# A graph network on one core: the final norm and feed-forward joined to the last stage, the residual sum kept on chip

### What does this kernel compute?

```python
h = jnp.maximum(_layernorm(x, axis=-1), 0.0)
x = x + _L2_gnn_ref(h, edge_index, node_vec1, ...)     # 4 blocks: norm, attention, norm, feed-forward
h = jnp.maximum(_layernorm(x, axis=-1), 0.0)
x = x + _L3_gnn_ref(h, edge_index, ...)

def _L3_gnn_ref(x, ...):
    enc = x
    for l in range(2):                                 # L = 2, 8 heads of 64
        q = (x @ Wq[l] + bq[l]); k = (x @ Wk[l] + bk[l]); v = (x @ Wv[l] + bv[l])
        agg = attention over the edges (q at dst, k and v at src)
        x = agg + (x @ Ws[l] + bs[l]) + enc
    x = layer_norm(x, ln_g, ln_b)
    x = jax.nn.relu(x @ W1 + b1) @ W2 + b2 + x         # W1 512x1024, W2 1024x512
    x = layer_norm(x, ln_g, ln_b)
    return x + enc
```

### What was edited?

The residual is no longer spilled and loaded again: once a tile of the normalised input has been transposed, VectorE adds it to the residual tile in place, so that `res` holds x + enc. GpSimd's padding of the low parts of q moves to VectorE and to an earlier step, its padding of the transposed probabilities to a later step. One more projection tile stands ahead of the first transpose. The rows of the final norm are loaded in the first layer of the last stage, the second half of W2 gets a buffer of its own (`w3`). Two of the pieces of W2's first half are split between the last heads, the other ones behind them. The final part no longer is a block of its own. Its first norm is done by VectorE from PSUM in two passes, the second norm in two passes, of which the last one adds the residual; ScalarE writes the ReLU into PSUM and the high part from there.

```diff
-    last_steps += ["p0.0", "p0.1", "p1", "e0", "p2", "e1", "p3", "e2", "v0", "p4", "e3", "v1", "v2", "e4", "v3", "v4"]
+    last_steps += ["p0.0", "p0.1", "p1", "p2", "e0", "p3", "e1", "p4", "e2", "v0", "e3", "v1", "e4", "v2", "v3", "v4"]
...
+    w_raw.append(sb("w3_raw", "p", [128, C, D], FP32, C * D * 4))
+    w.append(pair("w3", "p", [128, C, D]))
...
-        for t in range(TILES):
-            if t == TILES - 1:
-                last_jobs.wait_filled(sp, f"p{t}")
-                load_w(sp, 2, "L3_gnn_Wk", 0, s_wl3)
-            last_jobs.wait_drained(sp, f"p{t}")
-            sp.dma_start(x_spill[:, t, :], res[:, t, :]).then_inc(s_sp, 16)
-        sp.wait_ge(s_sp, 16 * TILES)
-        last_jobs.wait_filled(sp, f"e{TILES - 1}")
-        sp.dma_start(res[:], xe[:]).then_inc(s_h, 16)
+        last_jobs.wait_filled(sp, f"p{TILES - 1}")
+        load_w(sp, 2, "L3_gnn_Wk", 0, s_wl3)
...
-                jobs.wait_filled(pool, f"n2_{TILES - 1}", at)
-                pool.wait_ge(s_pad, 1)
-                for n, (even, odd) in enumerate(ql):
-                    pool.memset(even[64:128, :].bitcast(FP32), 0.0).then_inc(s_qpad, 1)
-                    pool.wait_ge(s_qpad, 2 * n + 1)
-                    pool.memset(odd[0:64, :].bitcast(FP32), 0.0).then_inc(s_qpad, 1)
-                    pool.wait_ge(s_qpad, 2 * n + 2)
                 pool.wait_ge(s_wl3[0], 16)
                 split_weights(pool, steps, 0, s_wsp3[0])
...
                 split_weights(pool, steps, 2, s_wsp3[2])
-                pool.wait_ge(s_h, 16)
-                for part in pt:
-                    pool.memset(part[:, :, N:W].bitcast(FP32), 0.0).then_inc(s_ptpad, 1)
...
+                    if not more and name == f_order[0]:
+                        for even, odd in ql:
+                            dve.memset(even[64:128, :].bitcast(FP32), 0.0).then_inc(s_qpad, 1)
+                            dve.memset(odd[0:64, :].bitcast(FP32), 0.0).then_inc(s_qpad, 1)
...
                         e_lo(dve, t)
+                        dve.wait_ge(s_hn, t + 1)
+                        dve.tensor_tensor(res[:, t, :], res[:, t, :], xe[:, t, :], ALU.add).then_inc(s_sum, 1)
...
-        for name in ("N0", "e0", "N1", "e1", "N2", "e2", "N3", "v0", "e3", "N4", "v1", "v2", "e4", "v3", "v4"):
+        for name in ("N0", "N1", "e0", "N2", "e1", "N3", "e2", "N4", "e3", "v0", "e4", "v1", "v2", "v3", "v4"):
...
+            sp.wait_ge(s_vd3, it * TILES + TILES)
             if more:
-                sp.wait_ge(s_vd3, it * TILES + TILES)
+                load_row3(sp, 1, row(a["L3_gnn_ln_g"]))
+                load_row3(sp, 2, row(a["L3_gnn_ln_b"]))
                 load_row3(sp, 0, block_of("L3_gnn_bv", it + 1).to_broadcast([R, D]))
+            else:
+                load_row3(sp, 0, row(a["L3_gnn_b2"]))
...
                 load_half(sp, 0, a["L3_gnn_W2"][0:D, :])
+                jobs.wait_filled(sp, f"pv{HEADS3 - 1}")
+                load_half(sp, 3, a["L3_gnn_W2"][D:2 * D, :])
...
+    left = LAYER_POOL[LAYER_POOL.index(f"scale:s{HEADS3 - 1}_{TILES - 1}") + 1:]
+    left.sort(key=lambda op: "qkv".index(op[2]))
...
+                if it + 1 == LAYERS and op in left:
+                    continue
...
+                    if it == 0 and u == 3:
+                        pool.wait_ge(s_sum, TILES)
+                        last_jobs.wait_filled(pool, f"e{TILES - 1}")
+                        for part in pt:
+                            pool.memset(part[:, :, N:W].bitcast(FP32), 0.0).then_inc(s_ptpad, 1)
...
+    final_steps = [f"n{t}.0" for t in range(C)] + [f"n{t}.1" for t in range(C)]
+    final_steps += ["a0", "n4", "a1", "a2", "f0.0", "f1.0", "a3", "f2.0", "-", "-", "a4", "f0.1", "f1.1", "f2.1", "-"]
+    final_steps += [f"f{c}" for c in range(3, F)] + ["p0.0", "p0.1"] + [f"p{t}" for t in range(1, TILES)]
...
+    def final_pool(pool):
...
+        for op in left:
+            if op[2] == "q":
+                layer_split(pool, steps, LAYERS - 1, op)
+        for t in range(TILES):
+            rstd_of(t, t)
+        for op in left:
+            if op[2] != "q":
+                layer_split(pool, steps, LAYERS - 1, op)
+        pool.wait_ge(s_wl3[3], 16)
+        split_weights(pool, steps, 3, s_wsp3[3])
+        pool.wait_ge(s_row3[0], 16 * (LAYERS + 1))
+        for t in range(TILES):
+            final_jobs.wait_filled(pool, f"a{t}")
+            pool.tensor_tensor(nrm[:, t, :], nrm[:, t, :], rows[0][:], ALU.add).then_inc(z_nb, 1)
+            pool.tensor_tensor(res[:, t, :], res[:, t, :], rows[2][:], ALU.add).then_inc(z_xs, 1)
+        for t in range(TILES):
+            rstd_of(t, TILES + t)
...
+    def final_dve(dve):
...
+        for t in range(TILES):
+            s = final_jobs.wait_filled(dve, f"n{t}")
+            own(dve)
+            dve_stats(dve, steps, t, ps[s][0:R, 0:D], z_st)
+            if t > 0:
+                first_shift(t - 1)
+            first_norm(t)
+            if t > 1:
+                lo_t(t - 2)
+        first_shift(TILES - 1)
+        lo_t(TILES - 2)
+        lo_t(TILES - 1)
+        for c in range(F):
+            s = final_jobs.at[f"f{c}"][0]
+            dve.wait_ge(z_fh, c + 1)
+            dve.tensor_tensor(halves(ut[1][:, c, :]), wide(s), halves(ut[0][:, c, :]).bitcast(FP32),
+                              ALU.subtract).then_inc(final_jobs.drained[s], 1)
+        for t in range(TILES):
+            s = final_jobs.wait_filled(dve, f"p{t}")
+            dve.wait_ge(z_nb, t + 1)
+            dve.tensor_tensor(nrm[:, t, :], ps[s][0:R, 0:D], nrm[:, t, :], ALU.add).then_inc(final_jobs.drained[s], 1)
+            final_jobs.wait_drained(dve, f"p{t}")
+            dve_stats(dve, steps, t, nrm[:, t, :], z_st)
+            dve.wait_ge(z_st, TILES + t + 1)
+            if t >= 2:
+                dve.wait_ge(z_o, t - 1)
+            dve.scalar_tensor_tensor(out=yg[:, t % 2, :], in0=nrm[:, t, :], scalar=mv[:, t, 0:1], in1=rows[1][:],
+                                     op0=ALU.subtract, op1=ALU.mult).then_inc(z_y, 1)
+            dve.wait_ge(z_y, TILES + t + 1)
+            dve.wait_ge(z_xs, t + 1)
+            dve.wait_ge(z_rs, TILES + t + 1)
+            dve.scalar_tensor_tensor(out=res[:, t, :], in0=yg[:, t % 2, :], scalar=rstd[:, t:t + 1], in1=res[:, t, :],
+                                     op0=ALU.mult, op1=ALU.add).then_inc(z_o, 1)
...
         def _(pe):
             middle_pe(pe)
             layers_pe(pe)
...
-    with nc.Block() as block:
...
+            final_pe(pe)
```

More of the change, by code:

```diff
@@ L1178, in build @@
     y0 = sb("y0", "p", [R, 2, D])
-    s_xin, s_sp, s_h = sem("m_x_added"), sem("sum_spilled"), sem("h_copied")
+    s_xin, s_sum = sem("m_x_added"), sem("h_added")
     s_x, s_mask = sem("x_loaded_again"), sem("mask_loaded")
-    s_wl3 = [sem(f"l3_w{n}_loaded") for n in range(3)]
-    s_wsp3 = [sem(f"l3_w{n}_split") for n in range(3)]
+    s_wl3 = [sem(f"l3_w{n}_loaded") for n in range(4)]
+    s_wsp3 = [sem(f"l3_w{n}_split") for n in range(4)]
+    w_raw.append(sb("w3_raw", "p", [128, C, D], FP32, C * D * 4))
+    w.append(pair("w3", "p", [128, C, D]))
     hi_order = [n[3:] for n in LOOP_ACT if n[:3] == "hi:" and n[3] != "f"]
@@ L1727, in layers_sp, with layer_split @@
                 load_half(sp, 0, a["L3_gnn_W2"][0:D, :])
+                jobs.wait_filled(sp, f"pv{HEADS3 - 1}")
+                load_half(sp, 3, a["L3_gnn_W2"][D:2 * D, :])
+    def layer_split(pool, steps, it, op):
+        n, ready = {"w": (0, it * 32 + 32), "q": (1, it * 16 + 32), "k": (2, it * 16 + 32), "v": (0, it * 32 + 48)}[op[2]]
+        pool.wait_ge(s_wl3[n], ready)
+        split_weights(pool, steps, n, s_wsp3[n], [int(op[3])])
+    left = LAYER_POOL[LAYER_POOL.index(f"scale:s{HEADS3 - 1}_{TILES - 1}") + 1:]
+    left.sort(key=lambda op: "qkv".index(op[2]))
     def layers_pool(pool):
@@ L1732, in layers_pool @@
             for op in LAYER_POOL:
+                if it + 1 == LAYERS and op in left:
+                    continue
                 if op[:5] == "scale":
                     u = int(op[7]) * TILES + int(op[9])
+                    if it == 0 and u == 3:
[3 more added lines that the diff above has]
+                            pool.memset(part[:, :, N:W].bitcast(FP32), 0.0).then_inc(s_ptpad, 1)
                     pool_inverse(pool, steps, it * UNITS3 + u, s_ex3)
                     pool_scale(pool, it * UNITS3 + u, 0, 0, steps.sem, s_sc3, steps.n)
[L1737 to L1741, removed]
+                else:
+                    layer_split(pool, steps, it, op)
     def layers_dve(dve):
@@ L1812, in layers_act @@
                     if name == "t0_0":
-                        act.wait_ge(s_h, 16)
+                        act.wait_ge(s_sum, TILES)
                     act_hi(act, jobs, name, 0, pt_view(0, int(name[3])), blocks(jobs.at[name][0], TILES, R), s_hi3)
@@ L1910, in layers_pe @@
                         ins.then_inc(jobs.filled[s], 1)
+    nrm = sb("nrm", "pt", [R, TILES, D], FP32, 4096)
```

(183 more changed lines are left out.)

### What does the profiler show before the change?

How to read it: one execution, slowest core, us unless ns; L and a number is a source line. 1 busy time by engine, 2 the same in 40 slices (tenths; PEclk the granted TensorE clock), 3 DMA queues, 4 the chain that set the end, 5 groups by cost and what they waited for, 6 DMA issues and landing times. The chain is left out here.

```text
span 1227.1 us, 20866 instructions
## 1 busy us (share of the span) xinstructions
PE 1103.0 (90%) x6814; PEld 1011.1 (82%) x6814; DVE 841.5 (69%) x1631; ACT 509.6 (42%) x897; POOL 718.8 (59%) x972
## 2 busy tenths in 40 slices
PE   7889788859999999999999999988799999997775
PEld 6778777739998799888998899876799889996664
DVE  7999878565665756756676656754478857876645
ACT  5334333323542145322551235323476636765311
POOL 3452490363557755576656765596556857577662
PEclk9889988769999999999999999998899999998888
DMA  5000010231202112023021211222201110020101
GB/s 118 1 1 1 1 32 35 87 102 52 78 2 72 51 54 78 1 79 96 2 77 44 78 45 70 87 94 70 83 1 51 55 35 1 21 84 14 63 27 42
DMA packets 40264, 60.79 MB, mean 50 GB/s; under 512 B 13864, under 2 KB 14114, under 8 KB 39537
## 3 DMA queue, kind: packets, MB, share of 16 engines
q1 hardware_dynamic: 40162, 59.47, 15.1%
HBM read 52.76 MB, written 5.41 MB: 47 GB/s over the span
## 5 line engine op out<-in xcount | busy, mean ns | idle before, releaser
L353 POOL TENSOR_TENSOR w_lo<-w_raw,w_hi 128x512 fp32r<-128x512 f32 x152 | 201.7, 1327 | 12.7
L313 PE MATMUL ps<-yt_hi,w_hi 128*128 128x314 f32 x640 | 201.9, 315 | 4.4 <-DVE yt_lo L1955 3.0
L313 PE MATMUL ps<-yt_hi,w_lo 128*128 128x314 f32 x640 | 198.0, 309 | 0.0
L313 PE MATMUL ps<-yt_lo,w_hi 128*128 128x314 f32 x640 | 197.7, 309 | 0.0
L432 POOL TENSOR_SCALAR prob<-prob,rinv 125x628 f32<-125x628 f32 x160 | 126.9, 795 | 105.3 <-DVE rinv L417 86.5
L376 ACT ACTIVATE pt_hi<-ps 125x625 fp32r<-125x625 f32 x160 | 109.4, 695 | 111.1 <-PE ps L335 110.0
L661 PE MATMUL ps<-oh_s,oh_d 125*125 125x314 bf16 x800 | 126.5, 320 | 22.4 <-DVE oh_s L559 19.4
L661 PEld LDWEIGHTS ps<-oh_s,oh_d 125*125 125x125 bf16 x800 | 113.1, 147 | 35.5 <-DVE oh_s L559 28.1
L350 POOL TENSOR_SCALAR w_hi<-w_raw 128x512 fp32r<-128x512 f32 x152 | 98.8, 650 | 71.9 <-DMA w_raw<-L_gnn_wo 37.7
L313 PEld LDWEIGHTS ps<-yt_hi,w_hi 128*128 128x128 f32 x640 | 122.1, 191 | 6.9 <-DVE yt_lo L1955 3.6
L335 PE MATMUL ps<-ident,prob 125*125 125x125 f32 x800 | 110.5, 275 | 15.7 <-POOL prob L432 10.9
(11 more groups left out here) (288 smaller groups left out, 2876.8 us busy)
## 6 DMA issues: line engine op xcount, KB each, us to landing
w_raw<-L_gnn_m_w SPq DMA_DIRECT2D x8, 1024.0 KB, 5.4
w_raw<-L_gnn_W SPq DMA_DIRECT2D x6, 1024.0 KB, 5.4
w_raw<-L_gnn_wv SPq DMA_DIRECT2D x4, 1024.0 KB, 6.5
w_raw<-L_gnn_wq SPq DMA_DIRECT2D x4, 1024.0 KB, 5.4
w_raw<-L_gnn_wk SPq DMA_DIRECT2D x4, 1024.0 KB, 7.3
w_raw<-L_gnn_wo SPq DMA_DIRECT2D x4, 1024.0 KB, 6.1
w_raw<-L_gnn_Wv SPq DMA_DIRECT2D x2, 1024.0 KB, 6.2
w_raw<-L_gnn_Wq SPq DMA_DIRECT2D x2, 1024.0 KB, 5.3
```

The costliest lines, as they stand in the source:

```text
L313: ins = pe.matmul(out_ap, lhs(i, kk), rhs(j, kk), start=kk == 0 and n == 0, stop=kk == count - 1 and n == 2)
L353: pool.tensor_tensor(w[slot][1][:, kk, 0:cols], w_raw[slot][:, kk, 0:cols], w[slot][0][:, kk, 0:cols].bitcast(FP32), ALU.subtract).then_in ...
```

### How fast was the old version?

| what | value |
| --- | --- |
| median of 3 runs | 1226.74 us (1226.6 to 1229.4) |
| profiled execution, its own time | 1228.88 us |
| span of the profiled execution | 1227.1 us |
| PE busy | 1103.0 us (90%) |
| PEld busy | 1011.1 us (82%) |
| DVE busy | 841.5 us (69%) |
| POOL busy | 718.8 us (59%) |
| ACT busy | 509.6 us (42%) |
| mean granted clock of TensorE | 0.948 |

### What did the forecast say?

The prediction took TensorE's waits, not its work, as the bound at the last stage's entry and behind its last attention head. 1226.7 - 15 - 18.4 gave about 1193 us, with 1183 to 1205 us holding it 8 times in 10.

### Did it help?

The edit saved 2.4% of the run time.

The changed kernel takes 1197.32 us (median of 4 runs, 1196.49 to 1202.08) against 1226.67 us of the kernel before: a ratio of 0.9758, 95% interval 0.9728 to 0.9789, or 29 us with 26 to 33 us inside the interval. The profiled execution took 1196.49 us, its span is 1194.7 us, 32.4 us under the span of before.

What follows compares the result with a forecast made beforehand.

Steps and rivals of the forecast that it cites:

- Entry: Entry to the last stage: nearly all of TensorE's 5.90 and 6.68 us waits go, plus 3 us of slow clock; about 15 us.
- The forecast's rival: Waits only change owner to the busier VectorE, with weight splits earlier on GpSimd; ends near 1236 us; slower given 0.03.
- The second wait: Last stage's entry: TensorE's 6.68 us for the first scaled probabilities, said to follow from GpSimd's 8.30 us wait for the residual copy.
- Feed-forward earlier by 4.5 us at its end: Behind the last head: barrier and 6.92 us wait for norm's rows go, but norms cost VectorE about 2.9 us a tile.
- The 7.3 us gap in front of the product with W2: Between feed-forward and last product, 1177.0 to 1184.3, while second weights were still being split; claimed to go, 7.3 us.
- W2's product without its slow start: The last product, following without the gap, loses its slow start; 2.3 us.
- Tail: Behind the last product: 12.4 us become about 8, as three queued three-pass tiles become one two-pass tile; 4.3 us go.
- The five steps: Entry 15 us, feed-forward end 4.5, gap before the last product 7.3, its slow start 2.3, stretch behind it 4.3.

### Why was the prediction right in its size, and which of its steps were not?

The forecast was 1193 us; 1197.32 us were measured, a gain of 29 us (26 to 33) for the 34 us forecast. The main cause of the gain is the entry to the last stage together with the residual sum that stays on the chip: with these alone, on the old final block, the kernel took 1205.24 us, 22 of the 29 us; by its trace 16.9 us of them lie in the entry and 6.3 us in a gap in front of the last product, which shrank with it. The joined final part is worth the remaining 7.5 us by ratio, by the traces mostly ahead of the feed-forward (3.6 us) and behind the last product (3.8 us).

**Entry, forecast 15 us; the traces show 16.9 us.** The step counted 5.9 us of TensorE's wait for the first normalised tile, 6.7 us of its wait for the first scaled probabilities, and 3 us of slow clock. Right in its size. With the old order of projection tiles and transposes and with the padding of q's low parts back on GpSimd, all else as changed, TensorE waited 5.92 us for the first normalised tile again and the load of W1, the first feed-forward matrix, came 9.1 us later; the other 7.8 us belong to the spill and the copy that are gone. The granted clock was full (1.00) from 830 to 840 us and from 880 to 890 us, where it had been 0.66 and 0.73. That is up to 6 us in the two windows, and the forecast counted 3 us of it; how much of the surplus is clock was not separated. The forecast's rival, that the waits only pass to VectorE with its added work, did not show: TensorE was busy for all 10 us from 830 to 840 us, and VectorE for 6.3 us.

**The second wait was put on the wrong link.** The forecast said that TensorE's 6.68 us wait for scaled probabilities follows from the 8.30 us in which GpSimd waits for the copy of the residual. With just this wait moved behind the splits of the skip weights the time did not change (1227.01 us, ratio 1.0001, 0.9979 to 1.0023), and GpSimd then waited 10.91 us for the skip weights. In the kernel before, the same wait stood hidden behind the one for the copy (timeline, GpSimd's first split of the skip weights):

```profile
874.72 0.62 POOL L350 TENSOR_SCALAR w_hi<-w_raw 128x512 fp32r<-128x512 f32 x1 [2.66 <-DMA w_raw<-L_gnn_Ws]
```

GpSimd's list has two of these splits ahead of the first scaling, so TensorE's wait ends only behind them; no run put the scaling first. The link is the transfer: the 1.25 MB copy was issued 4.5 us ahead of these weights, and they took 13.6 us to land, against 5.2 us in the changed kernel and 7.5 us in the one with the old order but no copy (first the page's view of the transfers before, from 845 to 880 us, then after, from 845 to 870 us: KB each, us to landing).

```profile
res<-xe SPq DMA_DIRECT2D x1, 1250.0 KB
w_raw<-L_gnn_Ws SPq DMA_DIRECT2D x1, 1024.0 KB, 13.6
```

```profile
w_raw<-L_gnn_Ws SPq DMA_DIRECT2D x1, 1024.0 KB, 5.2
```

In windows of the kernel before (length, busy times, clock, DMA share, GB/s) the 16 DMA engines are busy to 0.92 while both run, and to 0.29 and 0.33 in the tail, where the copy lands at about 871.9 us (GpSimd's padding starts there) and the weights at about 874.5 us.

```profile
864.00:868.00 4.00, 4.00 (x30) 4.00 (x29) 1.90 (x3) 3.18 (x5) 0.00 (x0) 1.00 0.92 196
868.00:871.50 3.50, 3.40 (x24) 3.18 (x23) 1.71 (x4) 1.43 (x3) 0.00 (x0) 1.00 0.29 119
871.50:874.00 2.50, 2.43 (x17) 2.17 (x15) 2.13 (x4) 1.66 (x4) 0.16 (x2) 1.00 0.33 125
```

The Trainium skill, "DMA: Bandwidth & Descriptors", section "Why a DMA increments its semaphore by 16 and not by 1", says that a copy is spread over the largest number of engines up to 16 that divides the outermost dimension of both its sides; worked out from that, 125 partitions get 5 of 16 (0.31). Its section "Queues, rings and completion order" says that each engine takes the descriptors of its ring in order. The shares of 0.29 and 0.33 agree with the first. That a load over all 16 engines lands only when the 5 have worked off the copy fits the 13.6 us, but it is not shown: no run here changed the shape of the copy, and a bias row of 250 KB, issued 3.3 us behind the weights, runs in the same tail.

**Feed-forward earlier by 4.5 us at its end; the traces show 2.0 us.** This is the term that was mis-sized: the lead was 16.9 us at W1's load and 18.9 us at the end of the feed-forward's first products. The step named a wait of 6.92 us for the norm's rows as a thing that goes. It was on the chain only because it ended last among waits of nearly the same end: with the rows loaded early on the old final block VectorE's wait of 0.84 us ahead of its norm was gone, and the time stayed (ratio 0.981 against 0.982). What VectorE pays was sized well: forecast 2.9 us a tile, 2.86 us from one tile's statistics to the next. But the stretch from the first statistics to the third low part, which lets the products start, took 13.3 us before and takes 13.0 us now, so what was won is nearly all at the start: 4.03 us lay between the last head's sum and the first statistics before (timeline), and 1.66 us are left.

```profile
1131.50 0.69 DVE L357 BATCH_NORM_STATS2 stats<-z 125x6 f32<-125x512 f32 x1 [4.03 <-ACT z L2048]
```

Even of that start 1 us was left unused: only one tile's three transposes ran ahead of the last head's sum; with the first tile's transposes kept together the statistics began 0.68 us behind it and the feed-forward 1.0 us earlier.

**The 7.3 us gap in front of the product with W2, the feed-forward's second matrix; gone, as forecast.** The forecast named the late splits of the weights but not why they were late. The reason is GpSimd's own sequence, not the buffer. With W2's second half in the buffer that it shared with W1 before, nothing was lost (1194.88 us, ratio 0.9736 against 0.9758, intervals overlapping), and with the residual kept on the chip but the old final block the gap fell to 0.95 us. In the kernel before GpSimd waited for the spilled residual and then did ten additions, five of them of the residual (7.6 us together), before it split anything (timeline):

```profile
1150.16 1.27 POOL L1985 TENSOR_TENSOR xo<-xo,res 125x512 f32<-125x512 f32 x1 [9.38 <-DMA xo<-x_spill]
...
1164.48 1.19 POOL L350 TENSOR_SCALAR w_hi<-w_raw 128x512 fp32r<-128x512 f32 x1
```

**W2's product without its slow start, forecast 2.3 us; 2.45 us** (30.42 against 27.97 us for the same 120 matmuls). It now follows busy time, not 7.3 us of idle time, and the granted clock of its first stretch is 1.00 instead of 0.57 (windows, first before, then after):

```profile
1184.30:1190.00 5.70, 5.69 (x15) 4.46 (x16) 0.00 (x0) 0.00 (x0) 0.00 (x0) 0.57 0.00 0
```

```profile
1158.10:1164.00 5.90, 5.90 (x27) 4.71 (x26) 1.06 (x2) 1.45 (x2) 0.00 (x0) 1.00 0.00 0
```

**Tail, forecast 4.3 us; 3.8 us.** From the end of the last product to the end of the span it was 12.4 us and is 8.6 us, where the forecast had 8.

The five steps add to 33.4 us as forecast and to 32.4 us in the two traces. That the sums agree so well is in part luck: 1.9 us more at the entry stand against 2.5 us less at the feed-forward. The rest of the distance to the medians is the 2.2 us by which the profiled execution of before lay above its median, and the 0.8 us by which the one after lay below its own.

### What carries over to other kernels?

The transfer that an engine waits for is not yet the price of that wait: ask what the same engine would wait for next. Here one wait of 8.3 us was worth nothing, since the next operand landed 2.7 us later, and a wait of 6.9 us at the head of the chain was worth at most 0.8 us. The spill and its reload cost here what stood behind them, once in the DMA queue (a weight load landing after 13.6 instead of 5.2 us) and once in the in-order list of the engine that consumes them (a wait of 9.4 us and 7.6 us of additions ahead of the first weight split). Taking them away closed most of the gap in front of W2's product (7.3 us to 0.95 us); giving the weights a buffer of their own brought nothing that could be measured.

### What did the runs show that was not expected?

An operation of GpSimd on 125x1 elements took as long as the VectorE operation beside it. In the last tile's tail of the changed kernel (timeline, VectorE, then GpSimd):

```profile
1187.93 0.75 DVE L2024 SCALAR_TENSOR_TENSOR yg<-nrm,mv,row 125x512 f32<-125x512 f32 x1
1189.59 0.75 DVE L2029 SCALAR_TENSOR_TENSOR res<-yg,rstd,res 125x512 f32<-125x512 f32 x1 [0.91 <-POOL rstd L1950]
```

```profile
1187.98 0.75 POOL L1947 TENSOR_SCALAR rstd<-mv 125x1 f32<-125x1 f32 x1 [4.10 <-DVE mv L360]
```

The same GpSimd operation takes 0.19 us at 1113.46 us, where the VectorE operation beside it reads one of its operands from PSUM:

```profile
1113.41 0.75 DVE L1987 SCALAR_TENSOR_TENSOR yg<-ps,mv,row 125x512 f32<-125x512 f32 x1
1113.46 0.19 POOL L1947 TENSOR_SCALAR rstd<-mv 125x1 f32<-125x1 f32 x1 [4.81 <-DVE mv L360]
```

The 0.56 us more stand on the chain that ends the kernel: VectorE waits 0.91 us for the reciprocal root behind it. The Trainium skill, "GPSIMD Engine Reference", section "Key points", says that GpSimd shares its SBUF interfaces with VectorE, with contention when a VectorE instruction has two SBUF inputs; these rows agree. No run changed it.
